# A gated convolution block on TensorE: depthwise convolution over four rows at a time on two row tiles

### What is the reference?

```python
# x: (4, 128, 128, 512) = batch, channels, rows F, tokens T; H = 256
y = x * rsqrt(mean(x * x, axis=channels) + 1e-6) * g
ab = einsum('oc,bcft->boft', w_in, y) + b_in          # w_in: 512 x 128
a, b = ab[:, :H], ab[:, H:]
y = a * sigmoid(b)
y = depthwise_conv(y, w_dw, 3 x 3, padding=[(1, 1), (2, 0)]) + b_dw
y = silu(y)
out = x + einsum('co,boft->bcft', w_out, y) + b_out   # w_out: 128 x 256
```

### Which lines change?

- Half 0 is convolved for two pairs (a quad of rows) in one accumulation: an output block is 16 channels x 8 positions, and the 128 input partitions become two row tiles of 64, one for each 64 channels. A unit has 3 fronts x 2 x 3 matmuls for each tile, 36 in all, with 64 rows each; a quad has 4 units. The two tiles write to two banks (p_c). Before, a pair had 4 units of 12 matmuls of 128 rows.
- The b projection has one bank in place of two: each row is projected, and goes through tanh, by itself.
- The mean squares are read from PSUM on ScalarE and no longer on VectorE.
- The moves of z go out in two halves (8 DMAs for a pair in place of 4), stores row by row, and moves of y are issued before the spread of rinv. s1 has two buffers, x 10 slots in place of 9, y1 3 in place of 4.
- The order of work of every engine's loop is new, and the output projection runs one step later.

```diff
-Q = 32
-G = 128 // Q
-X_SLOTS, Y1_SLOTS, BLOCK_SLOTS = 9, 4, 4
+QUAD = 2
+Q = 16
+TILES = 2
+K = 128 // TILES
+POS = ROWS * PH
+G = 128 // (TILES * Q)
+FRONTS_PER_QUAD = QUAD + 1
+X_SLOTS, Y1_SLOTS, BLOCK_SLOTS = 10, 3, 4
...
-        p_b = ps("p_b", [128, ROWS, T])
+        p_b = ps("p_b", [128, T])
         p_a = ps("p_a", [128, ROWS, T])
         p_o = ps("p_o", [128, T])
-        p_blk = ps("p_blk", [128, T])
-        p_norm = p_blk[:, TB:TB + CHUNK]
+        p_c = ps("p_c", [128, TILES, T])
+        p_norm = p_c[:, 0, TB:TB + CHUNK]
...
             for s in range(1, FRONTS):
-                move_y(s)
-                if s + 2 >= 4:
-                    send_rinv(s + 2)
+                if s == 1:
+                    move_y(1)
+                gather_ms(s + 3)
                 load(s + 4)
-                if s + 2 >= 4:
-                    spread_rinv(s + 2)
-                move_z(s - 3)
-                gather_ms(s + 3)
-                store(s - 4)
+                move_z(*((s - 3, 0) if s % 2 == 0 else (s - 4, 1)))
+                move_z(*((s - 4, 1) if s % 2 == 0 else (s - 3, 0)))
+                send_rinv(s + 3)
+                store(s - 6, 1)
+                store(s - 5, 0)
+                move_y(s + 1)
+                spread_rinv(s + 3)
...
-                if s - 1 >= 2:
-                    half_up(s - 1, 1)
-                silu_block(s - 4, 3)
-                if s - 1 >= 2:
-                    block_high(s - 1)
-                if s - 2 >= 1:
+                if s >= 2:
+                    square(s + 3)
+                s1_high(s - 5)
+                z0_high(s - 5)
+                silu_block(2 * s - 6)
+                if s >= 2:
+                    half_up(s, 1)
+                tanh(s + 1, 0, 0)
+                if s >= 2:
+                    mean_squares(s + 3)
+                if s >= 3:
                     first_tap(s - 2)
+                tanh(s + 1, 0, 1)
+                silu_taps(s - 3)
+                silu_block(2 * s - 5)
...
-                todo = [(dp, dj, w, v) for dp in range(2) for dj in range(2)
+                todo = [(dp, dj, w, v) for dp in range(FRONTS_PER_QUAD) for dj in range(2)
                         for w, v in ((block_lo, yb_hi), (block_hi, yb_hi), (block_hi, yb_lo))]
                 for i, (dp, dj, w, v) in enumerate(todo):
-                    last = nc.tensor.matmul(conv_bank(n), w[:, g, dp, dj, :],
-                                            v[:, (m + dp) % BLOCK_SLOTS, g, dj:dj + TB],
-                                            start=i == 0, stop=i == len(todo) - 1)
+                    for t in range(TILES):
+                        rows = slice(t * K, (t + 1) * K)
+                        last = nc.tensor.matmul(conv_bank(u, t), w[rows, g, dp, dj, :],
+                                                v[rows, (QUAD * k + dp) % BLOCK_SLOTS, g, dj:dj + TB],
+                                                start=i == 0, stop=i == len(todo) - 1)
                 last.then_inc(blk_ready, 1)
...
             for s in range(1, FRONTS):
+                project_z0(s - 6, 1)
+                conv(2 * s - 6)
                 if s >= 2:
                     project_a(s, 1)
-                conv(s - 3, 2)
-                project_out(s - 4, 0)
-                conv(s - 3, 3)
-                project_out(s - 4, 1)
-                if s + 3 >= 5:
+                project_b(s + 1, 0, 0)
+                if s >= 2:
                     sum_squares(s + 3)
-                project_b(s + 1, 0)
-                conv(s - 2, 0)
+                project_s1(s - 5, 0)
+                project_b(s + 1, 0, 1)
+                conv(2 * s - 5)
+                project_z0(s - 5, 0)
+                project_b(s + 1, 1, 0)
                 project_a(s + 1, 0)
-                conv(s - 2, 1)
-                project_b(s + 1, 1)
+                project_s1(s - 5, 1)
+                project_b(s + 1, 1, 1)
```

More of the change, by code:

```diff
@@ L60, in moves, with conv_bank, b_rows_to @@
         return (m - DIRECT) // 2 + 1
[L62 to L68, removed]
+    UNITS_OF_CONV = G * PAIRS // QUAD
+    SPARE = UNITS_OF_CONV - 3
+    def conv_bank(u, t):
+        return (p_a if u >= SPARE and u % 2 else p_c)[:, t, 0:TB]
+    def b_rows_to(m, h):
+        return sum(len(halves_of(i)) for i in range(m)) * HB + h * len(halves_of(m))
+    TWO_OUT = ROWS * (PAIRS - 4)
     def out_bank(n):
-        return p_b[:, 1, :] if n > TWO_OUT and n % 2 else p_o[:, :]
+        return (p_b if n > TWO_OUT and n % 2 else p_o)[:, :]
     def tap_runs(m, kh):
@@ L79, in x_slot @@
         return (row + 1) % X_ROWS
[L81 to L90, removed]
     ctx = ExitStack()
@@ L179, in conv_block @@
         x_loaded = [sem(f"x_loaded{i}") for i in range(X_SLOTS)]
-        stored = [sem(f"stored{i}") for i in range(2)]
+        stored = [[sem(f"stored{r}_{i}") for i in range(2)] for r in range(ROWS)]
         mean_ready, diagonal_ready, direct_ready = sem("mean_ready"), sem("diagonal_ready"), sem("direct_ready")
@@ L193, in conv_block @@
         blk_ready, zb_ready = sem("blk_ready"), sem("zb_ready")
-        z_moved = [sem(f"z_moved{i}") for i in range(2)]
+        z_moved = [[sem(f"z_moved{i}_{j}") for j in range(2)] for i in range(2)]
         first_done, tap_done, z1_ready = sem("first_done"), sem("tap_done"), sem("z1_ready")
@@ L209, in load @@
                     return
[L210 to L213, removed]
+                old = m - X_SLOTS
+                if old >= 0:
+                    sp.wait_ge(stored[0][old % 2], 16 * (old // 2 + 1))
+                if old >= 1:
+                    sp.wait_ge(stored[1][(old - 1) % 2], 16 * ((old - 1) // 2 + 1))
                 lo, hi = max(0, ROWS * m - 1), ROWS * m + 1
@@ L256, in move_y, with move_z, store @@
                     sp.wait_ge(yb_lo_ready, m)
-                for q in range(ROWS * PH):
-                    sp.dma_start(yb[q * Q:(q + 1) * Q, :, :], y0[:, m % 2, q // PH, q % PH, :]).then_inc(y_moved, 16)
-            def move_z(m):
+                for at in range(POS):
+                    sp.dma_start(yb[at:128:POS, :, :], y0[:, m % 2, at // PH, at % PH, :]).then_inc(y_moved, 16)
+            def move_z(m, half):
                 if not valid(m, PAIRS):
                     return
-                sp.wait_ge(zb_ready, G * (m + 1))
+                sp.wait_ge(zb_ready, TILES * (G * (m // QUAD) + (half + 1) * G // 2))
                 if m >= 2:
                     sp.wait_ge(z0_lo_ready, m - 1)
-                for q in range(ROWS * PH):
-                    sp.dma_start(z0[:, m % 2, q, :], zb[q * Q:(q + 1) * Q, m % 2, :, :]).then_inc(z_moved[m % 2], 16)
-            def store(m):
+                for at in range(POS):
+                    place = POS * (m % QUAD) + at
+                    sp.dma_start(z0[K * half:K * (half + 1), m % 2, at, :], zb[place * Q:(place + 1) * Q, half, :, :, :]
+                                 ).then_inc(z_moved[half][m % 2], 16)
+            def store(m, r):
                 if not valid(m, PAIRS):
                     return
[L272 to L275, removed]
+                n = ROWS * m + r
+                sp.wait_ge(o_ready, n + 1)
+                sp.dma_start(out[:, n, :], xr[:, x_slot(n), :]).then_inc(stored[r][m % 2], 16)
             load(0)
@@ L294, in _ @@
             for s in range(1, FRONTS):
-                move_y(s)
-                if s + 2 >= 4:
-                    send_rinv(s + 2)
+                if s == 1:
+                    move_y(1)
+                gather_ms(s + 3)
                 load(s + 4)
-                if s + 2 >= 4:
-                    spread_rinv(s + 2)
-                move_z(s - 3)
-                gather_ms(s + 3)
-                store(s - 4)
[L304 to L308, removed]
+                move_z(*((s - 3, 0) if s % 2 == 0 else (s - 4, 1)))
[5 more added lines that the diff above has]
+                spread_rinv(s + 3)
+            store(PAIRS - 5, 1)
+            move_z(PAIRS - 3, 1)
+            move_z(PAIRS - 2, 0)
+            move_z(PAIRS - 1, 0)
+            move_z(PAIRS - 2, 1)
+            move_z(PAIRS - 1, 1)
+            for m in range(PAIRS - 4, PAIRS):
+                store(m, 0)
+                store(m, 1)
             for m in (PAIRS - 2, PAIRS - 1):
-                sp.wait_ge(stored[m % 2], stores_done(m))
+                for r in range(ROWS):
+                    sp.wait_ge(stored[r][m % 2], 16 * (m // 2 + 1))
         @blk.gpsimd
@@ L314, in _ @@
             nc.gpsimd.memset(neg_half[:, :], -0.5)
+            nc.gpsimd.memset(eps[:, :], EPS)
             nc.gpsimd.memset(eye[:, :], 0.0).then_inc(zeroed, 1)
-            for q in range(128 // Q):
-                pool.wait_ge(zeroed, q + 1)
+            for i in range(TILES * POS):
+                pool.wait_ge(zeroed, i + 1)
                 nc.gpsimd.affine_select(out=eye[:, :], in_=eye[:, :], compare_op=ALU.not_equal, fill=1.0,
```

(168 more changed lines are left out.)

172 lines of the change are left out of this document (70 added, 102 removed).

### What did one profiled run look like?

How to read it: one execution, slowest core, us unless ns; L and a number is a source line. 1 busy time by engine, 2 the same in 40 slices (tenths; PEclk the granted TensorE clock), 3 DMA queues, 4 the chain that set the end, 5 groups by cost and what they waited for, 6 DMA issues and landing times.

```text
span 527.4 us, 8749 instructions; the slowest of 8 cores (520.9 to 527.4 us)
## 1 busy us (share of the span) xinstructions
PE 497.8 (94%) x2970; PEld 412.0 (78%) x2970; DVE 477.4 (91%) x490; ACT 422.9 (80%) x495; POOL 418.4 (79%) x201
## 2 busy tenths in 40 slices
PE   3867789999999999999999999999999999999997
PEld 3334678888888888888888888878877888888893
DVE  3577989999999999999999999989999899999993
ACT  2566798888988888888988888879887888888761
POOL 2358768988888889998898889799887979888630
PEclk9998899999999999999999999999999999999999
DMA  6154457776766677774566667887778567444444
GB/s 172 41 149 101 113 147 175 200 184 159 166 180 173 182 188 174 199 190 124 181 190 169 189 180 181 156 173 166 185 172 190 163 177 186 127 144 130 121 121 159
DMA packets 61735, 85.41 MB, mean 162 GB/s; under 512 B 15356, under 2 KB 48764, under 8 KB 61692
## 3 DMA queue, kind: packets, MB, share of 16 engines
q1 hardware_dynamic: 61692, 84.87, 62.6%
HBM read 33.73 MB, written 16.90 MB: 96 GB/s over the span
## 4 chain that ended last, share of the span: by engine, by line
PE 70%; POOL 11%; issue 4%; ACT 3%; DVE 0%; ACTq 0%; POOLq 0%
PE p_blk L882 27%; PE p_b L801 13%; PE p_a L801 12%; PE p_o L907 7%; PE p_o L910 7%; PE p_blk L814 2%; POOL xn L348 2%; POOL z_lo L379 2%; POOL xn_lo L355 2%; POOL yb_lo L363 2%; POOL s_lo L371 2%; ACT z_hi L516 2%; PE p_a L882 1%; ACT sig L451 1%; PE p_b L882 1%
## 5 line engine op out<-in xcount | busy, mean ns | idle before, releaser
L716 DVE SCALAR_TENSOR_TENSOR p_tap<-y,wdw,p_tap 128x1024 f32<-128x1024 f32 (+1 forms) x240 | 290.4, 1216 | 7.3 <-ACT p_tap L486 1.5
L882 PE MATMUL p_blk<-yb_hi,block_lo 128*128 128x256 f32 x488 | 138.4, 284 | 6.9 <-DVE ms_row L671 3.8
L882 PE MATMUL p_blk<-yb_hi,block_hi 128*128 128x256 f32 x488 | 137.7, 282 | 0.0
L882 PE MATMUL p_blk<-yb_lo,block_hi 128*128 128x256 f32 x488 | 137.5, 282 | 0.0
L379 POOL TENSOR_TENSOR z_lo<-z,z_hi 128x1024 fp32r<-128x1024 f32 x30 | 72.3, 2408 | 40.4 <-ACT z_hi L516 40.4
L882 PEld LDWEIGHTS p_blk<-yb_hi,block_lo 128*128 128x128 f32 x488 | 92.3, 189 | 14.9 <-issue 9.8
L443 ACT ACTIVATE sig<-p_b,bin_half 128x1024 f32<-128x1024 f32 (+1 forms) x66 | 72.6, 1100 | 35.4 <-PE p_b L801 35.4
L882 PEld LDWEIGHTS p_blk<-yb_hi,block_hi 128*128 128x128 f32 x488 | 92.4, 189 | 4.9
L882 PEld LDWEIGHTS p_blk<-yb_lo,block_hi 128*128 128x128 f32 x488 | 92.5, 190 | 0.0
L348 POOL TENSOR_TENSOR xn<-xr,rinv_b 128x1024 f32<-128x1024 f32 x30 | 72.4, 2413 | 20.3 <-DMA rinv_b<-rinv_dram 20.0
L363 POOL TENSOR_TENSOR yb_lo<-yb,yb_hi 128x1024 fp32r<-128x1024 f32 x33 | 72.9, 2208 | 15.0 <-ACT yb_hi L463 15.0
(11 more groups left out here) (115 smaller groups left out, 915.6 us busy)
## 6 DMA issues: line engine op xcount, KB each, us to landing
yb<-y SPq DMA_DIRECT2D x132, 128.0 KB, 3.2
xr<-x SPq DMA_DIRECT2D x32, 512.0 KB, 5.0
z<-zb SPq DMA_DIRECT2D x128, 128.0 KB, 3.4
rinv_b<-rinv_dram SPq DMA_DIRECT2D x31, 512.0 KB, 5.8
out<-xr SPq DMA_DIRECT2D x28, 512.0 KB, 3.6
out<-xr SPq DMA_DIRECT2D x8, 256.0 KB, 3.1
ms_sb<-ms_row SPq DMA_DIRECT2D x31, 4.0 KB
rinv_dram<-rinv SPq DMA_DIRECT2D x31, 4.0 KB, 2.8
```

Source lines behind the costliest of these rows:

```text
L716: last = nc.vector.scalar_tensor_tensor(out=after[:, r:r + n, :], in0=y1[:, at:at + n, kw:kw + T], scalar=wdw[:, kh * KW + kw:kh * KW + kw ...
L882: last = nc.tensor.matmul(conv_bank(n), w[:, g, dp, dj, :], v[:, (m + dp) % BLOCK_SLOTS, g, dj:dj + TB], start=i == 0, stop=i == len(todo) ...
```

### How fast was the old version?

| | before |
|---|---|
| time, median of 3 runs | 526.47 us (526.4 to 529.63) |
| profiled execution: its span | 527.4 us on the slowest core (cores 520.9 to 527.4) |
| TensorE busy | 497.8 us, 94% |
| VectorE busy | 477.4 us, 91% |
| ScalarE busy | 422.9 us, 80% |
| GpSimd busy | 418.4 us, 79% |
| chain that ended last: TensorE's share | 70%, of it the convolution's matmuls into p_blk 27% |
| mean granted TensorE clock | 0.994 of full speed |

### What was predicted before the run?

It took TensorE to set the pace, with VectorE and ScalarE soon level at 13.9 us a pair; 14.4 us a pair saves 16 us, start and end give 2 back: 526.5 - 14 = 512 us, range 499 to 529.

### What happened to the run time?

Change in run time: +3.2%.

| | before | after |
|---|---|---|
| time, median | 526.44 us | 545.44 us (541.95 to 546.62) |
| ratio to before | | 1.0322, 95% interval 1.0272 to 1.0373 |
| profiled execution: its span | 527.4 us | 540.2 us on the slowest core |
| TensorE, VectorE busy | 497.8, 477.4 us | 491.0, 471.2 us |
| ScalarE, GpSimd busy | 422.9, 418.4 us | 442.2, 420.1 us |

What follows compares the result with a forecast made beforehand.

Steps and rivals of the forecast that it cites:

- That the row tiles overlap: Convolution on TensorE: two row tiles run side by side, 36 slots or 4.3 us a pair, 1.4 us less than before.
- guess of 0.4 us a pair for going in and out of the tiles: TensorE: four changes into and out of tiled matmuls at a guessed 0.1 us each, taking a pair from 13.5 to 13.9 us.
- The strongest rival: Convolution on TensorE: weights loaded twice as often, no overlap, 2.9 us more a pair, about 615 us; slower by over 1%: 0.18.
- The pace of 14.4 us a pair, worth 16 us: Steady loop: a pair takes 14.4 us instead of 14.9, saving 0.5 us for each of 32 pairs, 16 us.
- three engines have 13.9 us of work: Steady loop: TensorE, VectorE (without the mean squares) and ScalarE (with them and more tanh starts) each reach 13.9 us a pair.
- GpSimd stays at 13.4: Steady loop: GpSimd's busy time stays at 13.4 us a pair, below the three other engines.
- the 0.5 us that the prediction added for fixed orders and the one bank: Steady loop: fixed engine orders and b's one bank, tying TensorE to each tanh, raise a pair from 13.9 to 14.4 us.
- One bank for b: b projection: one bank ties TensorE to each tanh; more waits there, or partial tile overlap, would end near 530 us.
- 2 us for a slower start and a longer end: Start and end: the third set of blocks and the longer lag of the output give 2 us back.

### Why was the prediction right and wrong?

The prediction was 512 us, from 499 to 529, and the kernel took 545 us, 3.2% more than the 526 us before.

**The main cause.** GpSimd normalises each front (the rows of one pair on the input side) with rinv, the inverse root of its mean squares. One DMA sends rinv to DRAM and a second, the spread, brings it back to all partitions. The changed queue of DMAs issues the moves of y between the two; before, only a load of x stood there. The queue works in order, so the spread waits for VectorE to write y (its first gate of the step) and then for 2.5 us of issuing, though rinv was sent long before (sent at 46.10 us and spread at 54.81 in the first case), and GpSimd waits for rinv to land. In the first four steps of the loop this is dear: three waits of 18.6 us in all, and the four steps took 64.4 us where they take 52.5 with the spread ahead of the moves. Later GpSimd, which has 13.4 us of work a pair, waits 1.3 us in every step, and a step takes 14.59 us where it takes 14.26 without. The changed kernel took 545.4 us (ratio 1.0322); with these two lines exchanged and nothing else it took 523.2 us (ratio 0.9924). With only two of the four moves ahead of the spread it took 533.8 us, in the middle.

**That the row tiles overlap: right.** The prediction read this from the sum of squares, whose four column tiles seemed to run side by side. A couple of 64-row matmuls starts every 0.12 us, as one full matmul did. Its guess of 0.4 us a pair for going in and out of the tiles was a little low: a unit shows about 0.3 us, so 0.6 for the two units of a pair. The strongest rival, no overlap and 615 us, did not come (its own terms, 2.9 us for each of 32 pairs on 526, give 619).

**The pace of 14.4 us a pair, worth 16 us: the step that failed.** It said: three engines have 13.9 us of work, GpSimd stays at 13.4, so 14.4. It summed the work of the engines and left out what GpSimd waits for. The 30 steps of the loop from the gate of front 2 to that of front 32 took 14.79 us each, not 14.4, and saved 3.7 us, not 16. Of them the first four lost 6.3 us, which the prediction had no term for, and the other 26, at 14.59 us, saved 10.0. With the spread of rinv first the 30 took 14.10 each, 14.26 in the steady part, and saved 24 us: the order of the DMA queue was the missing term. That 14.26 comes so near to 14.4 is in part luck: with the spread first TensorE is busy in all of the time from 120 to 300 us, so what it does takes about 14.3 us a pair and not the 13.9 of the sum. VectorE (13.9), ScalarE (13.6) and GpSimd (13.3) stay below it, and the 0.5 us that the prediction added for fixed orders and the one bank covered the difference. The prediction named no queue at all, though the diff moved that very line, and GpSimd already waited 17.2 us for rinv from 120 to 470 us of the kernel before. A queue that stands at a wait holds back everything behind it; that had to be followed for the spread as one follows an engine.

**One bank for b: named as a risk, small in the loop.** From 120 to 470 us TensorE waited 2.8 us in all for tanh in the changed kernel, and 0.3 us once the spread went first. In the first 120 us it waited 19.9 us for it (11.9 with the spread first, 1.4 in the kernel before), so the one bank is a candidate for the slower start; no run isolates it. The clock is another: from 40 to 54 us, where TensorE is busy 8.7 of the 14 us, the mean granted clock was 0.63 of full speed (0.88 in the kernel before, 0.52 with the spread first), a mix of its two levels, 1.2 and 2.4 GHz. From 67 to 80 us, behind a wait of 6.2 us of TensorE for tanh, it was 0.77 in the changed kernel and 1.00 in the other two, so a part of what the order of the queue costs in the first steps may be lost through the clock. No run shows how much.

**2 us for a slower start and a longer end: the other step that failed.** The prediction put 2 us to both together, without a sum. It was 16.5 us in the profiled executions: 4.7 to the first gate of front 2, 11.8 from that of front 32 to the end. This part remains when the queue is mended (51.6 us to the gate of front 2, and 46.4 us from that of front 32 to the end), and takes back most of what the faster loop gives: 24 us gained, 18 lost, 523 us in place of 512. What was tried: the late start of VectorE's taps, 56.3 in place of 40.4 us, is not it, as with the taps a step earlier the kernel took no less (547.2 us; and 523.95 with the spread first and the third set of blocks later as well, with taps ending 16 us sooner than with the spread first alone). In this last kernel, eight of the last moves of z issued from a second queue gave 3.9 us back (520.0 in place of 523.95 us). For the rest of the longer end there is only an argument from the diff: the gate is one loop step further ahead and the output one step further behind than before (fronts s + 1 and pair s - 5 in one step, where it was s and s - 4), so more of the pipeline has to be emptied after the last front. No run isolates that.

### What carries over to other kernels?

When the order of DMAs in a queue is changed, write beside each what it waits for and how long it is issued, and ask for the DMA with the least slack what stands ahead of it: a wait and four issues of 0.6 us were enough to undo 20 of the 24 us that the loop could save, more than half of it in the four steps in which the loop fills. Sum the work of every engine, but add for each the waits it already has in the trace; an engine at 13.4 of 14.3 us has room for about 0.9 us of lateness in a step. Its 1.3 us of waiting made a step 0.33 us longer, and no more. A deeper pipeline has to be filled and emptied; here start and end took 16.5 us more, for which it is one candidate and was not tried alone. Count the steps between first stage and last store before and after.

### What did the runs show of the hardware?

Two row tiles of 64 that write to two banks run side by side with no loss: 0.12 us for two matmuls of 256 columns, as for one of 128 rows. Changing from full to row-tiled matmuls cost 0.2 us, changing back 0.09. The time in which one queue issues a small move was 0.6 us (2.49 us for four moves of y) and did not depend on the size, 128 KB for a move of y and 64 KB for one of z (2.52 us for four of them). The landing of the spread of 512 KB took 3.8 to 6.7 us between 120 and 470 us of the changed kernel (median 4.1), and 4.7 to 8.2 us in the kernel before (median 5.9), and a schedule with little slack for it differed from step to step, and from core to core: the cores of the kernel with half the moves ahead ended between 521.3 and 532.9 us.
